# The mixing weights multiplied in on ScalarE, and a block's values divided by their sums on GpSimd

**Profiler page.** The page is one execution under the profiler, slowest core; times in us unless marked ns, Lnnn a source line. Parts: engine busy times, 40 slices in busy tenths (PEclk is TensorE's granted clock), DMA queues, the critical chain, the costliest instruction groups (busy, mean ns, idle before and its releaser), DMA issues.

```text
span 873.0 us, 12682 instructions
## 1 busy us (share of the span) xinstructions
PE 721.3 (83%) x3291; PEld 523.5 (60%) x3291; DVE 650.5 (75%) x1810; ACT 541.3 (62%) x1549; POOL 525.0 (60%) x480
## 2 busy tenths in 40 slices
PE   2122797999999999999889899998798898889991
PEld 1011574787777778777668667765454565566660
DVE  3797988889998898998897858877677765532432
ACT  5413344566766777686657668666767766657671
POOL 4836678395584693874845525474346377767552
PEclk9999999999999999999999999999968999999996
DMA  7799949990000000000001000015112122226425
GB/s 223 211 121 123 121 73 125 129 123 15 2 13 1 0 1 2 1 5 2 1 1 43 26 5 24 11 44 176 38 37 65 45 82 69 71 68 187 126 79 159
DMA packets 71546, 57.77 MB, mean 66 GB/s; under 512 B 5580, under 2 KB 65044, under 8 KB 71348
## 3 DMA queue, kind: packets, MB, share of 16 engines
q1 hardware_dynamic: 65396, 43.39, 30.7%
q0 software_dynamic: 6080, 13.58, 4.7%
HBM read 27.50 MB, written 29.44 MB: 65 GB/s over the span
## 4 chain that ended last, share of the span: by engine, by line
PE 41%; DVE 26%; issue 11%; POOL 11%; ACT 8%; DMA 2%; SPq 1%; POOLq 0%; DVEq 0%; ACTq 0%
POOL av_l L1900 6%; PE bank L615 5%; PE bank L616 5%; PE bank L622 4%; PE bank L849 3%; PE bank L533 3%; DVE z_l L1156 3%; POOL planes L1955 3%; DVE osum_l L1030 3%; ACT terms L1718 2%; PE bank L604 2%; PE bank L670 2%; POOL zl_l L1906 2%; DVE sc_l L996 2%; PE bank L671 2%
## 5 line engine op out<-in xcount | busy, mean ns | idle before, releaser
L1906 POOL TENSOR_TENSOR zl_l<-z_l,zh_l 128x512 fp32r<-128x512 f32 x128 | 166.2, 1305 | 148.4 <-ACT zh_l L1668 148.3
L1718 ACT ACTIVATE terms<-bank,w_out_l 128x128 f32<-128x128 f32 x512 | 163.7, 498 | 91.2 <-PE bank L672 86.6
L1900 POOL TENSOR_TENSOR av_l<-sc_l,kd_l 128x512 f32<-128x512 f32 x124 | 150.9, 1252 | 47.1 <-ACT sc_l L1611 38.4
L615 PE MATMUL bank<-zh_l,wqkvhi_l 128*128 128x512 f32 x384 | 157.8, 411 | 1.7 <-ACT qT_l L1677 1.7
L616 PE MATMUL bank<-zh_l,wqkvlo_l 128*128 128x512 f32 x384 | 154.4, 402 | 0.0
L622 PE MATMUL bank<-zl_l,wqkvhi_l 128*128 128x512 f32 x384 | 112.4, 401 | 1.4 <-POOL zl_l L1906 1.4
L1156 DVE TENSOR_TENSOR z_l<-x0T_l,bank 128x512 f32<-128x512 f32 x128 | 86.9, 679 | 28.1 <-PE bank L604 24.8
L1668 ACT ACTIVATE zh_l<-z_l 128x512 fp32r<-128x512 f32 x128 | 85.1, 665 | 26.7 <-PE bank L622 20.2
L1955 POOL DMA_INDIRECT planes<-res_l,dest_l x78 | 76.0, 975 | 35.0 <-issue 28.0
L1030 DVE TENSOR_REDUCE osum_l<-av_l 128x32 f32<-128x512 f32 x128 | 82.7, 677 | 11.8 <-POOL av_l L1900 11.6
L615 PEld LDWEIGHTS bank<-zh_l,wqkvhi_l 128*128 128x128 f32 x384 | 73.9, 193 | 22.6 <-issue 6.9
(11 more groups left out here) (282 smaller groups left out, 1574.3 us busy)
## 6 DMA issues: line engine op xcount, KB each, us to landing
sorted<-zero_row SPq DMA_DIRECT2D x2, 8775.0 KB, 75.9
xs_l<-sorted SPq DMA_DIRECT2D x78, 65.0 KB
parts_l<-planes SPq DMA_DIRECT2D x16, 256.0 KB, 5.2
w_ff_l<-in_w_ff SPq DMA_DIRECT2D x8, 384.0 KB, 6.3
xT_l<-in_xT SPq DMA_DIRECT2D x8, 256.0 KB, 4.1
x<-in_x_tok SPq DMA_DIRECT2D x1, 2048.0 KB, 9.3
out<-x SPq DMA_DIRECT2D x8, 256.0 KB
planes<-res_l,dest_l POOLq DMA_INDIRECT x78, 2.2
```

The lines of the kernel that those rows point to most:

```text
L615: e.matmul(bank[i], wqkv[0][:, k, i, :], zh[n % RING], start=k == 0, stop=False)
L1718: e.activation(terms[four // 2][:, :, n % 8], ob[:, col(i)], ACT.Copy, bias=0.0, scale=w_out[b % 2][:, j, n:n + 1]).then_inc(*out_act.up(b ...
L1900: e.tensor_tensor(dst, p, v, ALU.mult).then_inc(*av_made.up(av_count(b, n)[0], "av"))
L1906: e.tensor_tensor(zl[n % RING], z[n % 3], zh[n % RING].bitcast(F32), ALU.subtract).then_inc(*z_split.up(n, "z"))
```

**Timings so far.**

| | us |
|---|---|
| median of 3 runs | 874.56 |
| lowest and highest run | 871.04, 876.95 |
| the profiled execution, device time | 874.79 |
| its span | 873.0 |
| TensorE busy / VectorE / ScalarE / GpSimd | 721.3 / 650.5 / 541.3 / 525.0 |

**Reference program.**

```python
# first layer, inside each token: heads attend to heads
kx = kx.reshape(B, N, H, D)                       # H = 16, D = 8
scores = jnp.einsum('bnhd,bnjd->bnhj', q, k) / math.sqrt(D)
A = jax.nn.softmax(scores, axis=-1)
out = jnp.einsum('bnhj,bnjd->bnhd', A, v).reshape(B, N, F)
...
# second layer: six terms, each with its mixing weight, then the first matrix int_W1
w = jax.nn.softmax(aw)
cat = jnp.concatenate([w[0] * h, w[1] * t, w[2] * m, w[3] * n, w[4] * r, w[5] * s], axis=-1)
return _mlp_ln(cat, int_W1, int_b1, int_W2, int_b2, int_g, int_be)
```

**Modification.**

`scale_values` moves from VectorE's function to GpSimd's, in the same step, with a signal of its own (`vals_pool`) for those who wait for "scaled": TensorE's `values_turned` and VectorE's `total` two blocks later. `cond_weights` moves from VectorE to ScalarE, in the same step 40, as an activation Copy with the weight as its scale, with a signal `mixed_act`, for which VectorE's `cond_sum` and TensorE's `cond_base` now wait.

```diff
-    vals_dve = signal("vals_dve", *numbered(("r", 16), "scaled"))
+    vals_dve, vals_pool = signal("vals_dve", *numbered(("r", 16))), signal("vals_pool", "scaled")
...
         def values_turned(b):
...
-            w.wait_ge(*vals_dve.at(b, "scaled"))
+            w.wait_ge(*vals_pool.at(b, "scaled"))
...
# VectorE
-        def scale_values(b):
-            on = osum.rearrange("p t (h d) -> p t h d", d=HD)
-            w.wait_ge(*vals_dve.at(b, "r15"))
-            w.wait_ge(*total_dve.at(b, "inverse"))
-            e.tensor_tensor(on, on, den[b % 2].unsqueeze(3).broadcast_to([P, TILES, HEADS, HD]), ALU.mult).then_inc(
-                *vals_dve.up(b, "scaled"))
...
-        def cond_weights():
-            w.wait_ge(loaded["p1"], 16)
-            w.wait_ge(*setup_dve.at(0, "aw"))
-            for k in range(6):
-                e.tensor_scalar(W1[:, k, :], W1[:, k, :], aw[:, k:k + 1], None, ALU.mult).then_inc(
-                    *cond_dve.up(0, f"w{k}"))
...
         def cond_sum():
-            w.wait_ge(*cond_dve.at(0, "w5"))
+            w.wait_ge(*mixed_act.at(0, "w5"))
...
-            due(g, VALS + 7, scale_values)
...
-            if g == AW:
-                cond_weights()
...
# ScalarE
+        def cond_weights():
+            w.wait_ge(loaded["p1"], 16)
+            w.wait_ge(*setup_dve.at(0, "aw"))
+            for k in range(6):
+                e.activation(W1[:, k, :], W1[:, k, :], ACT.Copy, bias=0.0, scale=aw[:, k:k + 1]).then_inc(
+                    *mixed_act.up(0, f"w{k}"))
...
# GpSimd
+        def scale_values(b):
+            on = osum.rearrange("p t (h d) -> p t h d", d=HD)
+            w.wait_ge(*vals_dve.at(b, "r15"))
+            w.wait_ge(*total_dve.at(b, "inverse"))
+            e.tensor_tensor(on, on, den[b % 2].unsqueeze(3).broadcast_to([P, TILES, HEADS, HD]), ALU.mult).then_inc(
+                *vals_pool.up(b, "scaled"))
...
                     if not av_on_dve(b, n):
                         av_product(b, n)
+            due(g, VALS + 7, scale_values)
```

More of the change, by code:

```diff
@@ L401, in build @@
     cond_pe = signal("cond_pe", "first", "second", "turned", "base", "bias")
-    cond_dve = signal("cond_dve", *numbered(("w", 6), ("o", 3), ("bn", 3), ("ag", 3), "eps", "seed",
+    cond_dve = signal("cond_dve", *numbered(("o", 3), ("bn", 3), ("ag", 3), "eps", "seed",
                                             ("n", 9), ("z", 3), "wx0", "wx", "base", ("t", 6), "bias", ("hi", 4),
                                             ("tmp", 4), ("lo", 4), "marks", "filled"))
-    cond_act = signal("cond_act", *numbered(("h", 3), ("T", 3)))
+    mixed_act, cond_act = signal("mixed_act", *numbered(("w", 6))), signal("cond_act", *numbered(("h", 3), ("T", 3)))
     tab_zeroed = signal("tab_zeroed", "tabT")
@@ L1010, in total @@
             if b > 1:
-                w.wait_ge(*vals_dve.at(b - 2, "scaled"))
+                w.wait_ge(*vals_pool.at(b - 2, "scaled"))
             e.tensor_reduce(den[b % 2], sc[b % 2], AX, ALU.add).then_inc(
@@ L1856, in _ @@
                 weigh_out(b, k)
+            if g == AW:
+                cond_weights()
             if g == MLP + 1:
```

**After the run.** New time over old: 0.9899, so faster.

The changed kernel takes 866.87 us (median of 7 runs, 865.34 to 871.34), the kernel before 875.01 on the same chips (7 runs, 871.04 to 879.97): a ratio of 0.9899, 95% interval 0.9872 to 0.9926. 8.1 us are gained; 7.6 were forecast, as 867.2 us. The profiled execution took 866.68, its span 864.9.

What follows compares the result with a forecast made beforehand. The prediction took TensorE, busy 83%, as the bound, with time won where it stands still. Its terms, -0.6 + 0.5 + 4.0 + 3.7 = 7.6 us, taken from 874.79 gave 867.2 us, range 862 to 872.

Steps and rivals of the forecast that it cites:

- What bounds the kernel: TensorE, busiest at 83% of the span: time is won only where TensorE stands still waiting for a moved instruction.
- VectorE is the bound: Rival: all that leaves VectorE comes back, 11.4 + 4.1 = 15.5 us, giving 859.3; chance 10%.
- The division's price: Duration of the division on GpSimd in each block: 1.27 us taken, with 1.20 and 1.68 kept as bounds.
- Block 0: GpSimd is free, so the division's longer duration delays TensorE's transposes: loss 0.6 us.
- Block 1: VectorE goes on earlier, its next z is ready 2 us earlier, TensorE's wait at 99.03 goes: gain 0.5 us.
- Block 2: Transposes 1.74 us earlier, and 2.25 more up to the output matmul as z is not held back: gain 4.0 us.
- Blocks 3 to 7: TensorE did not wait for the division there, so these blocks count as nothing, either way.
- The cover of 0.85 us: Block 4: time to spare between the division's end on GpSimd and TensorE's transposes, enough also for a division of 1.68.
- Mixing weights: Step 40, six to ScalarE: wait of 2.11 and slow stretch of 1.6 go, gain 3.7 us; price 1.9, cover 5.4.
- The clock: Rival: a wait left in block 2, or another, drops the clock and costs 1.7 us; time 870, chance 17%.
- The rule against it: VectorE and GpSimd share an SBUF port, so the moved division gives only -0.6 us; as a rival 871.7, chance 7%.

Runs made afterwards that it cites:

- held kernel: Mixing weights on ScalarE as in the changed kernel, division kept on VectorE; in blocks 1 to 7 GpSimd's second subtraction waits for the division; 866.54 us, ratio 0.9896.

**Why the prediction was right, step by step.**

**What bounds the kernel.** Right: TensorE gains where it stood still, and nothing that left VectorE elsewhere counted. The six multiplications back on VectorE, one a step, cost 0.4 us, not their busy time; the rival "VectorE is the bound" (859.3) falls.

**The division's price** is the mis-sized term: 1.07 us, not 1.27, and under the bound of 1.20 that was kept from the products of weights and values. Why this product of the same size is cheaper on GpSimd than the others was not tried. It is worth 0.2 us in blocks 0 and 2: there the wait that remains was put at 1.6 and is 1.38.

**Block 0**, loss 0.6: 0.70 and 0.37 us in the two pairs of traces (57.25 and 56.97 after, 56.55 and 56.60 before). Of the 0.70, 0.28 arise ahead of the division: the last sum ends at 56.05, in the first trace before at 55.77. So the division itself costs 0.4. With this block's division on VectorE it is gone (56.53).

**Block 1**, gain 0.5: between nothing and 0.75. The matmul that waited 0.50 at 99.03 before starts at 99.73 in the first trace after, later by the 0.70 of block 0 and no more; at 98.72 in the second, against 99.10. What decides is where the clock comes back up behind the wait of 2.26 us at 94.44: in the first trace the matmuls up to 99.7 took their 0.63 us each, as at the half clock. The forecast had no such term. With the division unmoved (mixing weights alone) the wait of 0.50 is missing too, and that matmul starts at 99.28, so the row of the forecast was itself partly chance. With no loss in block 0 the gain was about 1.0 (98.10 and 97.95 in two kernels).

**Block 2**, gain 4.0: the marks are 0.60 later than before at 117.75 and 3.54 earlier at the output matmul (151.24 for 154.78), so 4.1. In the table above block 3's transposes stand at 204.46 to 205.47 in the three traces with the division on VectorE, at 200.28 to 201.24 in the four with it on GpSimd: 4.2 in the mean, where blocks 0 to 2 were to give 3.9. The parts came as written: earlier transposes, no wait for z, no fall behind the wait that stayed.

**Blocks 3 to 7**, nothing: nearly. In block 3 the matmuls between transposes and output take 2.76 us (201.24 to 204.00) where they took 3.20 (204.85 to 208.05), since a wait of 0.17 for z is gone: 0.4 not counted. The cover of 0.85 us was read rightly: it is 0.86 in block 3 and 1.01 in blocks 4 and 5, and a doubled division costs 0.1 there.

**Mixing weights**, gain 3.7: 3.9 in the trace of that edit alone. But 1.6 of it is the clock's, and the clock falls there only in some executions: the division alone has 60.89 and 62.38 where both edits have 58.48 and 58.41, so 2.4 to 4.0 (3.6 between the means of the table's four rows with the wait and its three without). The price on ScalarE was 1.83 (1.9 estimated), and no matmul waited for it. The cover was larger than forecast: the 2.7 us taken for a step are the stretch from the transposes to the output matmul, less than a step; 16 steps take 58.43 us here, so one takes 3.65.

**The clock.** Two falls, block 2's and step 41's, are in no trace in which the wait there is gone or is 1.4 us or less. Others came and went by chance: at block 7 the trace was 9.6 us ahead (453.95 to 444.36) and at 590.31 it was 11.1, 3.5 more than forecast; the rest of the span gave back 3. In its last stage TensorE waited 2.42 us instead of 1.83 for rows of the sorted values and ran slow behind that. That the whole came within 0.5 us of the sum is partly such luck; the steps above are what the traces bear out.

**The rule against it.** VectorE's product sat until GpSimd's run of products had ended, 0.54 to 0.56 us after it in blocks 1 and 2 and in the held kernel, and 0.55 after it in blocks 3 and 7 of the kernel before (204.41 and 453.89, GpSimd's runs ending at 203.86 and 453.34). The Trainium skill, Perfetto Trace Analysis, Optimizing Scalar/DVE Operations, warns that an offload between the two might not help; here it gave 4 us, against that warning, since in GpSimd's own queue one subtraction stands ahead of the division instead of three. The Trainium skill, SBUF — State Buffer, Who interferes with whom, has a cause that the held kernel agrees with: a VectorE instruction with two SBUF inputs contends with GpSimd's reads, the one that comes second blocks altogether, and order decides. In block 2 the trace of before has it waiting through three instructions that stand back to back. That GpSimd's instructions held the division up is shown by the held kernel; that it was by a port, no run here shows.

**What to carry to other kernels.**

Ask of a slow instruction not how long it is but what stands behind it in its queue and what it waits for itself. Where a product on VectorE takes several times its least duration, look at GpSimd in the same stretch: reordering GpSimd by one wait did as much as moving the product. Where a long wait came with a fall of the clock in every trace (3.35 us here) and the shorter one in none (1.4), cutting it is worth the clock's part as well; waits near 2 us make a kernel's time a matter of chance by up to 1.6 us each, so edits worth 2 to 4 us need marks of several traces beside the medians.

**What the hardware showed that was not expected.**

The mixing weights, a product of a matrix with one factor per partition, sat behind GpSimd too, but in another way than the division. Spread one a step, they ended within about 0.1 us of the end of the one GpSimd instruction that was running: at 242.36 behind a subtraction that ended at 242.27, at 245.98 behind one at 245.90, at 253.23 behind one at 253.15. The one of 0.21 us started at 249.40, 0.1 us ahead of such an end. The division waited for the end of the whole run and 0.55 us more.

The run of six in the kernel before shows the same; by line (ns min/median/max), with the last of the six, and GpSimd beside it:

```profile
L1200 DVE TENSOR_SCALAR p<-p,aw x6: 273/678/1306, 238.6 to 242.4; 128x128 f32<-128x128 f32 x6
...
242.44 0.27 DVE L1200 TENSOR_SCALAR p<-p,aw 128x128 f32<-128x128 f32 x1
...
238.37 2.44 POOL L1900 TENSOR_TENSOR av_l<-sc_l,kd_l 128x512 f32<-128x512 f32 x2
240.76 1.29 POOL L1906 TENSOR_TENSOR zl_l<-z_l,zh_l 128x512 fp32r<-128x512 f32 x1
```

The first three of the six end at 239.71, 240.90 and 242.13, each 0.1 us after one of GpSimd's three instructions; the last three, with GpSimd idle, start 0.2 us apart and take 0.27. At that pace six take about 1.3 us, an estimate, so some 2.8 of the 4.08 us were waiting, more than the 2.11 that TensorE stood. So this edit, too, seems to have gained mainly by taking VectorE out of GpSimd's way; holding GpSimd back for the six instead was not tried.

One unchanged program, the division alone, took 865.9 and 876.3 us in two executions on two chips, whose traces differ by falls of the clock and by what follows from them.
